# Distance products between the transposes and ahead of the row sums, squared lengths from variances, six rows in sequence per partition, and spread transposes in attention

## The diff under test

In `distances`: the order on TensorE becomes four transposes, products of batch 0, four transposes, lengths of batch 0, ranks, `bb`; for batches 1 to 3 the products stand ahead of the lengths, from batch 4 on behind them. The squared lengths of x come from VectorE as variance x 512 x rstd squared, spread over a diagonal (`lens`), and two matmuls of ones with 400 columns make `bb`. `keep_ranks` on VectorE moves behind `squares(0)`; ScalarE squares the first context batch ahead of the last four copies of transposes. The context is handed over with its columns ordered so that a partition gets six rows in sequence, and the store to `dist` writes 120 pieces of six rows each, and one piece of two rows. In `attend`: the four transposes go behind groups 1, 2, 4 and 5, and three of the value products behind groups 3, 6 and 12.

```diff
-            act.dma_start(res["dist"][b, 0:P * (CT - 1), :].rearrange("(t p) j -> p t j", p=P),
-                         ds[:, b % 2, 0:CT - 1, :]).then_inc(ds_out[b % 2], 16)
-            act.dma_start(res["dist"][b, P * (CT - 1):C, :], ds[0:CR[-1], b % 2, CT - 1, :]).then_inc(ds_out[b % 2], 16)
+            act.dma_start(res["dist"][b, 0:WHOLE * CT, :].rearrange("(p t) j -> p t j", t=CT),
+                         ds[0:WHOLE, b % 2, :, :]).then_inc(ds_out[b % 2], 16)
+            act.dma_start(res["dist"][b:b + 1, WHOLE * CT:C, :], ds[WHOLE:WHOLE + 1, b % 2, 0:MORE, :]).then_inc(ds_out[b % 2], 16)
...
+            link(dve.tensor_tensor(length[:, :], rstd[:, :], rstd[:, :], ALU.mult))
+            link(dve.scalar_tensor_tensor(length[:, :], mv[:, :, 1], float(D), length[:, :], ALU.mult, ALU.mult))
+            dve.wait_ge(id1, 1)
+            dve.tensor_tensor(lens[:, :, :], ident[0:S, 0:S].unsqueeze(1).broadcast_to([S, B, S]),
+                              length[:, :].unsqueeze(2).broadcast_to([S, B, S]), ALU.mult).then_inc(lens_ok, 1)
             square_sums(0)
...
-            keep_ranks(dve, link)
             for n in range(B):
                 if n + 1 < B:
                     square_sums(n + 1)
                 squares(n)
+                if n == 0:
+                    keep_ranks(dve, link)
...
+            square(0)
+            for b in range(B - 4, B):
+                keep_T(b)
...
-                if n == 0:
-                    for g in range(2):
-                        act.wait_ge(xt_ok, 4 * g + 4)
-                        act.activation(xlq[:, :, g * 400:(g + 1) * 400], xlT[:, :, g * 400:(g + 1) * 400], ACT.Square,
-                                       scale=0.5).then_inc(xq_ok, 1)
...
+            for b in range(B // 2):
+                turn(b)
             products(0)
+            for b in range(B // 2, B):
+                turn(b)
             lengths(0)
...
-                pe.wait_ge(xq_ok, g + 1)
-                for k in range(KD):
-                    ins = pe.matmul(pbb[g][:, 0:400], ones[:, :], xlq[:, k, g * 400:(g + 1) * 400], start=k == 0, stop=k == KD - 1)
-                ins.then_inc(bb_mm, 1)
+                if g == 0:
+                    pe.wait_ge(lens_ok, 1)
+                pe.matmul(pbb[g][:, 0:400], ones[0:S, :], lens[:, 4 * g:4 * g + 4, :].rearrange("p b s -> p (b s)"),
+                          start=True, stop=True).then_inc(bb_mm, 1)
             for n in range(1, B):
-                lengths(n)
+                if n >= AHEAD:
+                    lengths(n)
                 products(n)
+                if n < AHEAD:
+                    lengths(n)
...
+        TURNS_AT, VALUES_AT = (1, 2, 4, 5), (3, 6, 12)
...
+            for j in range(2 * NG2):
+                group(j)
+                if j:
+                    head_means(j - 1)
+                if j in TURNS_AT:
+                    turn(HB + TURNS_AT.index(j))
+                if j in VALUES_AT:
+                    value_rows(2 + VALUES_AT.index(j))
+            value_rows(B - 3)
             head_means(2 * NG2 - 1)
...
-              "ctxT": _np.ascontiguousarray(ctx_rows.transpose(0, 2, 1))}
+              "ctxT": _np.ascontiguousarray(_np.concatenate([ctx_rows.transpose(0, 2, 1)[:, :, t::6] for t in range(6)], axis=2))}
```

More of the change, by code:

```diff
@@ L19 @@
 CR = [min(P, C - P * t) for t in range(CT)]
+WHOLE = C // CT
+TR = [len(range(t, C, CT)) for t in range(CT)]
+TO = [sum(TR[0:t]) for t in range(CT)]
+MORE = TR.count(WHOLE + 1)
 NB = P // B
@@ L85, in distances @@
         xlT = sb("xlT", [P, KD, B * S])
-        xlq = res["Wmem"][:, B * D:B * D + KD * B * S].rearrange("p (k n) -> p k n", k=KD)
+        length = sb("length_a", [S, B])
+        lens = res["Wmem"][0:S, B * D:B * D + B * S].rearrange("p (b s) -> p b s", s=S)
         bb = sb("bb", [P, B * S])
@@ L103, in distances @@
         st_ok, var_ok, rs_ok, xl_ok = sem("st_ok"), sem("var_ok"), sem("rs_ok"), sem("xl_ok")
-        tp_ok, xt_ok, xq_ok, bb_mm, bb_ok = sem("tp_ok"), sem("xt_ok"), sem("xq_ok"), sem("bb_mm"), sem("bb_ok")
+        tp_ok, xt_ok, lens_ok, bb_mm, bb_ok = sem("tp_ok"), sem("xt_ok"), sem("lens_ok"), sem("bb_mm"), sem("bb_ok")
         aa_ok, pd_ok, d2_ok, ds_ok = sem("aa_ok"), sem("pd_ok"), sem("d2_ok"), sem("ds_ok")
@@ L107, in distances @@
         zf, pads_set = sem("zf"), sem("pads_set")
-        TPT = 3
+        TPT, AHEAD = 3, 4
         below = sb("below", [CP - C, B, ST])
@@ L226, in squares @@
                 dve.wait_ge(aa_mm, b + 1)
-                dve.tensor_copy(aa[:, b * CT:b * CT + CT - 1], pa[b % 2][:, 0:CT - 1])
-                dve.tensor_copy(aa[0:CR[-1], b * CT + CT - 1:b * CT + CT], pa[b % 2][0:CR[-1], CT - 1:CT]).then_inc(aa_ok, 1)
+                dve.tensor_copy(aa[0:WHOLE + 1, b * CT:b * CT + MORE], pa[b % 2][0:WHOLE + 1, 0:MORE])
+                dve.tensor_copy(aa[0:WHOLE, b * CT + MORE:b * CT + CT], pa[b % 2][0:WHOLE, MORE:CT]).then_inc(aa_ok, 1)
                 dve.wait_ge(aa_ok, b + 1)
@@ L234, in squares @@
                         dve.wait_ge(pd_ok, 2 * b + t // TPT + 1)
-                    r, q = CR[t], t % TPT
+                    r, q = TR[t], t % TPT
                     ins = dve.scalar_tensor_tensor(d2[0:r, b % 2, t, :], pd[b % 2][t // TPT][0:r, q * S:(q + 1) * S],
@@ L268, in keep_T, with square @@
                 act.activation(xlT[:, :, b * S:(b + 1) * S], tp[b % 2][:, :, 0:S], ACT.Copy, scale=-2.0).then_inc(xt_ok, 1)
+            def square(n):
+                act.wait_ge(ct_in[n % NCT], 16 * (n // NCT + 1))
+                if n >= 2:
+                    act.wait_ge(cs_ok, n - 1)
+                act.activation(cq[n % 2][:, :, :], cT[n % NCT][:, :, :], ACT.Square).then_inc(cq_ok, 1)
             for g in range(B // 2):
@@ L272, in _ @@
                 act.activation(rstd[:, 2 * g:2 * g + 2], rstd[:, 2 * g:2 * g + 2], ACT.Sqrt).then_inc(st_ok, 1)
-                if g:
+                if 0 < g < B // 2 - 1:
                     keep_T(2 * g - 2)
                     keep_T(2 * g - 1)
-            keep_T(B - 2)
-            keep_T(B - 1)
-            for n in range(B + 3):
+            square(0)
+            for b in range(B - 4, B):
+                keep_T(b)
+            for n in range(1, B + 3):
                 if n < B:
[L280 to L283, removed]
-                if n == 0:
-                    for g in range(2):
-                        act.wait_ge(xt_ok, 4 * g + 4)
-                        act.activation(xlq[:, :, g * 400:(g + 1) * 400], xlT[:, :, g * 400:(g + 1) * 400], ACT.Square,
-                                       scale=0.5).then_inc(xq_ok, 1)
+                    square(n)
                 if n >= 3:
@@ L295, in _, with turn @@
             pe.wait_ge(on, 1)
-            for b in range(B):
+            def turn(b):
                 pe.wait_ge(xl_ok, b + 1)
@@ L311, in products @@
                     for k in range(KD):
-                        ins = pe.matmul(pd[b % 2][t // TPT][0:r, q * S:(q + 1) * S], cT[b % NCT][:, k, t * P:t * P + r],
+                        ins = pe.matmul(pd[b % 2][t // TPT][0:r, q * S:(q + 1) * S], cT[b % NCT][:, k, TO[t]:TO[t] + r],
                                         xlT[:, k, b * S:(b + 1) * S], start=k == 0, stop=k == KD - 1)
@@ L322, in lengths @@
                 for t in range(CT):
-                    ins = pe.matmul(pa[b % 2][0:CR[t], t:t + 1], cs[b % 2][:, t * P:t * P + CR[t]], ones[:, 0:1], start=True, stop=True)
+                    ins = pe.matmul(pa[b % 2][0:TR[t], t:t + 1], cs[b % 2][:, TO[t]:TO[t] + TR[t]], ones[:, 0:1], start=True, stop=True)
                 ins.then_inc(aa_mm, 1)
+            for b in range(B // 2):
+                turn(b)
             products(0)
+            for b in range(B // 2, B):
+                turn(b)
             lengths(0)
@@ L1488, in _ @@
             value_rows(1)
[L1489 to L1497, removed]
+            for j in range(2 * NG2):
[7 more added lines that the diff above has]
+            value_rows(B - 3)
             head_means(2 * NG2 - 1)
[L1499 to L1502, removed]
+            value_rows(B - 2)
+            scores(0)
+            value_rows(B - 1)
+            scores(1)
             for p in range(PAIRS + PB):
@@ L1578, in _ @@
             keep_values(1)
[L1579 to L1586, removed]
-            head_roots(2 * NG2 - 1)
[L1588 to L1592, removed]
+            for j in range(2 * NG2):
+                square(j)
+                if j:
+                    head_roots(j - 1)
+                if j in TURNS_AT:
+                    keep_T(HB + TURNS_AT.index(j))
+                if j in VALUES_AT:
+                    keep_values(2 + VALUES_AT.index(j))
+            keep_values(B - 3)
+            head_roots(2 * NG2 - 1)
+            keep_values(B - 2)
+            soft(0)
+            soft(1)
+            keep_values(B - 1)
+            soft(2)
+            soft(3)
             for p in range(PAIRS + PB):
```

## The program it belongs to

```python
def _pairwise_euclidean(a, b):            # a: 722 context rows, b: 100 normalised rows of x
    aa = jnp.sum(a * a, axis=-1)[:, None]
    bb = jnp.sum(b * b, axis=-1)[None, :]
    ab = a @ b.T
    return jnp.sqrt(jnp.maximum(aa + bb - 2.0 * ab, 0.0))
...
D = _pairwise_euclidean(small, large)     # then _dtw_cost(D), _backtrack: row after row
...
q = ln @ W_q                              # ln: normalised x, 100 rows a batch
kv = jnp.concatenate([xn @ W_kv, ln @ W_kv], axis=1)
...
qn = rmsnorm(q, q_gamma) * SCALE
kn = rmsnorm(k, k_gamma)
```

## The kernel as it stood

| what | value |
|---|---|
| time, median of 3 | 1257.22 us |
| profiled execution: its own time / its span | 1257.63 us / 1255.0 us |
| TensorE (PE) busy over the span | 1072.4 us, 85% |
| VectorE (DVE) busy over the span | 466.7 us, 37% |
| ScalarE (ACT) busy over the span | 340.8 us, 27% |
| 18.0 to 41.6 us: PE busy, granted clock | 17.07 us of 23.6, 0.90 |
| 41.6 to 89.0 us: PE busy, granted clock, DMA share | 46.59 us of 47.4, 0.94, 0.80 |
| 89.0 to 102.2 us: PE busy, DMA share | 0.26 us of 13.2, 0.64 |
| 825.0 to 859.3 us: PE busy, DVE busy | 32.32 and 21.63 us of 34.3 |
| 859.3 to 870.4 us: PE busy, granted clock | 7.40 us of 11.1, 0.69 |
| 870.4 to 897.6 us: PE busy, DVE busy | 25.21 and 23.34 us of 27.2 |
| 897.6 to 921.0 us: PE busy | 23.40 us of 23.4 |
| 921.0 to 1000.0 us: PE busy | 78.56 us of 79.0 |

### Its profile

How to read it: one execution, slowest core, us unless ns; L and a number is a source line. 1 busy time by engine, 2 the same in 40 slices (tenths; PEclk the granted TensorE clock), 3 DMA queues, 4 the chain that set the end, 5 groups by cost and what they waited for, 6 DMA issues and landing times. The chain is left out here.

```text
span 1255.0 us, 16888 instructions
## 1 busy us (share of the span) xinstructions
PE 1072.4 (85%) x5214; PEld 688.3 (55%) x5215; DVE 466.7 (37%) x1700; ACT 340.8 (27%) x804; POOL 208.2 (17%) x315
## 2 busy tenths in 40 slices
PE   6784679964927999999999999488999959999997
PEld 5782234531426777677767777344456645555554
DVE  4655888883570000010000000156744454112222
ACT  5323665771001222222222222133255410000000
POOL 0834030120020121112111112100000000111111
PEclk9898889976955999999999999888999967999999
DMA  7488104117504475855696566340000062000000
GB/s 288 120 179 248 47 1 142 68 67 206 183 27 151 140 252 177 303 190 188 196 331 198 190 202 196 100 132 0 1 1 2 2 202 87 1 0 1 14 14 26
DMA packets 76487, 152.78 MB, mean 122 GB/s; under 512 B 17722, under 2 KB 21946, under 8 KB 75598
## 3 DMA queue, kind: packets, MB, share of 16 engines
q1 hardware_dynamic: 63358, 131.21, 30.7%
q0 software_dynamic: 6928, 17.04, 6.2%
q10 hardware_dynamic: 6144, 3.84, 1.5%
HBM read 131.83 MB, written 20.25 MB: 121 GB/s over the span
## 5 line engine op out<-in xcount | busy, mean ns | idle before, releaser
L1269 ACT ACTIVATE att<-phid,b 128x128 f32<-128x128 f32 x216 | 79.4, 368 | 307.8 <-PE phid L1238 307.8
L1291 DVE TENSOR_TENSOR att<-py,att 128x512 f32<-128x512 f32 x27 | 18.7, 692 | 369.0 <-PE py L1246 369.0
L1238 PEld LDWEIGHTS phid<-tiles,W 128*128 128x128 f32 x896 | 111.5, 192 | 37.3 <-issue 37.3
L1238 PEld LDWEIGHTS phid<-tiles,Wmem 128*128 128x128 f32 x832 | 105.5, 195 | 38.9 <-issue 38.9
L1238 PE MATMUL phid<-tiles,W 128*128 x896 | 114.4, 276 | 1.1 <-issue 0.2
L1238 PE MATMUL phid<-tiles,Wmem 128*128 x832 | 108.3, 279 | 5.5 <-issue 4.5
L1246 PE MATMUL py<-W,att 128*128 128x512 f32 x224 | 110.0, 593 | 0.0
L1246 PE MATMUL py<-Wmem,att 128*128 128x512 f32 x208 | 102.2, 593 | 0.0
L2061 PE MATMUL bf<-xT_f,Wmem 128*128 128x400 f32 x256 | 93.0, 519 | 0.2 <-DVE h L2212 0.2
L2102 PE MATMUL acc<-hs,WoT 128*128 128x400 f32 x256 | 90.6, 505 | 0.0
L2212 DVE SCALAR_TENSOR_TENSOR h<-bf,wb 128x400 f32<-128x400 f32 x64 | 32.4, 568 | 131.2 <-PE bf L2092 130.1
(11 more groups left out here) (362 smaller groups left out, 1608.5 us busy)
## 6 DMA issues: line engine op xcount, KB each, us to landing
Wmem<-in_W SPq DMA_DIRECT2D x16, 2048.0 KB, 14.0
W<-in_W SPq DMA_DIRECT2D x16, 2048.0 KB, 11.9
cT<-in_ctxT SPq DMA_DIRECT2D x8, 1444.0 KB, 10.6
ctx_rows<-in_ctx SPq DMA_DIRECT2D x8, 1280.0 KB
Wmem<-in_Wkv SPq DMA_DIRECT2D x2, 2048.0 KB, 9.1
att<-in_b SPq DMA_DIRECT2D x16, 256.0 KB, 14.1
Wmem<-in_WiT SPq DMA_DIRECT2D x1, 4096.0 KB
WoT<-in_WoT SPq DMA_DIRECT2D x1, 4096.0 KB
```

Of the source, the lines that this page charges most:

```text
L1238: ins = pe.matmul(ph[j % NH][:, :], W1[u][:, k, j * P:(j + 1) * P], xgT[:, bass.ds(w, 1), k * P:(k + 1) * P].rearrange("p o t -> p (o t)") ...
L1269: act.activation(hT[:, j, :], ph[j % NH][:, :], ACT.Relu, bias=b1[:, bass.ds((e + u) * HJ + j, 1)]).then_inc(relu_ok, 1)
```

## Forecast, written ahead of the run

The prediction took TensorE to bound both the distance stage and attention's head. Net gains of 11 us (distances), 2 us (store) and 6 us (attention) summed to 19 us, so 1238 us, range 1231 to 1247.

## On the chip

Run time went down by 1.6%.

The kernel with the change takes 1237.63 us (median of four runs, 1235.0 to 1238.99), against 1257.4 us for the kernel before on the same chip. The ratio is 0.9839, 95% interval 0.9818 to 0.986: 20 us or 1.6% faster. The profiled execution took 1236.41 us and has a span of 1234.6 us, 20.4 us less than before.

What follows compares the result with a forecast made beforehand.

Steps and rivals of the forecast that it cites:

- The start of batch 1: Distance stage: shorter length matmuls, the 6.53 us wait gone, batch 1 and its sums no longer cold; some 15 us.
- Transposes behind the products of batch 0: Distance stage: the last four transposes, now following batch 0's products, cost time, within about 4 us of losses.
- The compares on GpSimd: Distance stage: start a few microseconds later, take 39.5 us, but still end before the stage does.
- Turning back at batch 4: Distance stage: VectorE's sums, delayed by the ranks, make TensorE wait a microsecond or two, within about 4 us of losses.
- The tail: Last store to first step of warp, 11.5 us before: store pieces of six rows instead of one save 2 us.
- Attention: Attention's head: spread transposes and value products fill TensorE's short waits; 6 us back from 7.7 idle and 2.1 slow clock.
- The way to end slower: Distance stage: waits keep TensorE's clock low, seven later batches run at 7.99 us; about 1265 us; chance of slower 0.04.

## Looking back

### Why the prediction was right

The predicted time, 1238 us, and the measured one, 1237.63 us (0.9839 of before, 0.9818 to 0.986), agree, and the main causes are those it named. But some terms were off in opposite directions, the reason for one wait was half wrong, and the 2 us of the tail were not shown. That the sum comes within a microsecond is luck: the four runs alone lie between 1235.0 and 1238.99 us.

The main cause: both places hang on TensorE, and the change takes waits and matmuls out of its path. In the distance stage its last products end 11.6 us earlier (76.6 us against 88.2); in the head of attention 8.6 us are gone (95.1 us against 103.7). Three parts were tried by themselves. With the squared lengths made by matmuls again, products ended 7.5 us later and the kernel was 5.0 us slower (0.9879 of before, 0.9859 to 0.99). With the order of before in the distance stage, they ended 3.9 us later in the trace, while the time, 0.9859 of before (0.9842 to 0.9876), is not told apart. With the attention part alone, the kernel before took 1249.79 us against 1255.32 us, a ratio of 0.9949 (0.993 to 0.9968), and its head 95.1 us.

**The start of batch 1: right in sum, half wrong in the reason for the wait.** The prediction gave some 15 us for four things: fewer matmuls, a wait gone, a batch and its sums no longer cold. In the traces the products of batch 1 end 17.3 us earlier; 1.2 of this are its sums, which only moved behind the products, and 1.3 come from the transposes (next paragraph), so some 15 remain. It said that the wait of 6.53 us goes since products now stand in its place. That is only half of it: with the old order put back, the wait was 3.31 us. The old wait was a chain through VectorE: eight matmuls of squared lengths, their copies, the ranks, only then the sums that TensorE wanted. Making the lengths from variances and the ranks later shortens that chain, so that the sums' matmuls of batch 1 start 7.1 us earlier even in the old order. By VectorE's timeline 3.8 us of this are the lengths and 3.0 the ranks; the ranks were not put back alone. The matmuls themselves shrank from 5.62 to 1.59 us, not to 0.7: the eight left 16 records in the trace and the two leave four, so the same rate gives 1.4. Nor does each execution gain as much here: in the traces of two more kernels with the same order up to batch 1 (with no turn at batch 4, and with the old store), these matmuls and batch 1 took 1.7 and 1.8 us longer together, at a granted clock of 0.60 in part, where it was 1.00 in the kernel after.

**Transposes behind the products of batch 0: the wrong way round.** The prediction set them down as a cost. The products of batch 0 began 3.3 us earlier for them (15.05 us against 18.34), and the matmuls of squared lengths 1.3 us earlier (25.78 against 27.12). The compares on GpSimd, expected a few microseconds later, began 0.7 us earlier (35.04 against 35.73) and ended at 74.9 us, ahead of the last products.

**Turning back at batch 4: right in kind, too small.** From batch 4 on the sums stand ahead of the products again, and the prediction set "a microsecond or two" for it. The trace shows a wait of 1.97 us, and behind it sums of 2.57 us instead of 1.34 and products of 6.94 us instead of 5.27: 4.9 us. Without the turn, the wait was gone and batch 4 took 5.27 us. What was left out is the clock: after a wait of 2 us the granted clock was 0.50 for some 6 us. The Trainium skill, TensorE: Matmul & The Clock Gate, section HAM oscillation, describes the same pattern, a wait for data after which each tile starts cold; the trace agrees with its half clock, though there the waits are for DMA and longer than this one, which was for VectorE. A shorter wait was followed by a cold stretch too: with the old store put back it was 0.61 us, and products of 7.00 us instead of 5.37 came behind it, with the clock at 0.50 from 50.3 to 52.3 us. One gain was left out as well: with 121 or 120 context columns a matmul instead of 128, the six other batches took 5.27 instead of 5.37 us, 0.6 us in all. So the 17.3 us, less 1.2 for the moved sums and 4.9 for the turn, with these 0.6, give the net 11.6 to within 0.2, where 11 were predicted.

**The tail: not shown.** The prediction gave the six-row store 2 us. The two traces seem to bear it out, 9.1 us from the last store to warp against 11.5. But with the store of before put back into the kernel after, warp started at 87.8 us against 88.2, and the ratio was 0.9852 (0.9828 to 0.9876), not told apart from 0.9839; a difference of 2 us would not stand out of these intervals, so the term is neither shown nor ruled out. From the start of the last root to warp it is 8.7 to 12.7 us from one kernel's profile to another's, with either store. The prediction took the size of the pieces for a gain in time. By the Trainium skill, DMA: Bandwidth & Descriptors, section Specifications, pieces under 512 bytes fall short of line rate; the old pieces were 460 bytes (115 numbers), and the queue's share did fall, from 22.0% to 15.5% of the stretch, but no gain in time can be told from it here. The spread lies in the wait for the last store to land, 3.6 to 7.7 us from the last root to the next load; what lengthens it was not tried and stays open.

**Attention: right, too small in the head.** Predicted 6 us, in the trace 8.6 in the head; the part alone was worth 6.4 us of the kernel's time (4.0 to 8.8). The prediction held back a part of TensorE's idle and cold time; most of it came back: 4.6 us of idle time and 4.0 us of busy time, of which the query and key groups' matmuls, now all at the full clock, make 2.6 us (48.7 to 46.1 us). Behind the head 0.4 us are lost in every kernel with this part (88.2 us or more from the first transposed probabilities to the last bias, against 87.8), perhaps since two score products now stand next to each other; that was not tested.

**The way to end slower** (clock low for all later batches, 1265 us) did not come: of the seven later batches, all but batch 4 ran in 5.2 to 5.3 us. Its price was too high besides, since batch 1 ran cold already before the change: six batches at 2.62 us more are 15.7 us, not 18.

### What to carry to other kernels

Before filling a wait on the bounding engine, follow the chain of what it waits for: here a shorter chain on VectorE took as much from the wait as the work that was put into it. Price a wait on TensorE with the cold stretch behind it: here 1.97 us of waiting cost 4.9, and 0.61 us cost 2.3 in another trace. And don't credit a part with a difference between two single traces: put that part back alone and see whether the difference follows it, and whether the time could show it at all.

### What was not expected of the hardware

In the profiled execution of the kernel after, the last projection of attention ran at a lower clock, although what TensorE did before it is the same as before the change. Windows of that stretch (its length, busy time and instructions of TensorE, its weight loads, VectorE, ScalarE and GpSimd, then the granted clock, DMA share, GB/s):

```profile
980.20:982.20 2.00, 1.16 (x13) 0.96 (x11) 0.88 (x3) 0.00 (x0) 0.00 (x0) 1.00 0.00 0
982.20:984.20 2.00, 1.41 (x4) 0.70 (x3) 0.00 (x0) 0.50 (x1) 0.00 (x0) 0.61 0.00 0
984.20:986.20 2.00, 2.00 (x3) 0.58 (x2) 0.00 (x0) 0.00 (x0) 0.00 (x0) 0.54 0.00 0
```

and of the kernel before:

```profile
1002.00:1004.00 2.00, 1.16 (x13) 0.98 (x11) 0.90 (x3) 0.00 (x0) 0.00 (x0) 1.00 0.00 0
1004.00:1006.00 2.00, 1.41 (x5) 0.58 (x4) 0.00 (x0) 0.50 (x1) 0.00 (x0) 1.00 0.00 0
```

The busy times match (1.16 and 1.41 of 2.00 us), yet the clock stayed at 1.00 before the change; the projection took 5.21 us instead of 3.68. That is 1.5 of the 1.9 us lost behind the head. In the traces of five further kernels, which all have the spread transposes and each differ from the kernel after in another part, the stretch from the last transposed probabilities to the last bias takes 9.0 to 9.1 us, as before the change, against 10.6 here: so it does not come with the spread transposes, and is seen in that one execution alone.

The distance stage has a second such place, at the matmuls of squared lengths. The kernel without the turn at batch 4 and the one with the old store have the order of the kernel after on TensorE up to batch 1. In the first the granted clock was 0.60 from 27.0 to 29.4 us, in the second 0.77 from 25.3 to 27.2 us and 0.60 from there to 30.4 us. TensorE was busy in all of these stretches, and for 6.66 of the 7.0 us and 4.96 of the 5.3 us ahead of them. In the kernel after the clock was 1.00 from 21.0 to 32.4 us.
